# Bias of the item projection moved from TensorE to VectorE, with reordered first loads, late row loads and first outputs, in a graph layer followed by a mixture of experts

## The edit

- The bias is copied to all 128 partitions of the weight array. TensorE no longer adds it; a new VectorE pass `h_add` adds it from PSUM into `h_sum` in SBUF, from which `h_high` and `h_low` then read. The bias preparation on VectorE (`bias_parts`) is gone.
- The weights are the first transfer, with a semaphore of their own (`wgt_in`). The constants come at chunk 3 and the x rows at chunk 4 of the first row block. A small ScalarE operation stands before the wait for the weights, and `h_high` follows the split of a chunk.
- The page addresses of eight late loads (experts 0 and 1) are read into registers ahead of the waits, the empty tails of experts 4 to 7 are filled later, and stores of y are moved around them.
- The first result (s = 0) is turned and written earlier: ahead of softmax on VectorE, ahead of `down(1)` on TensorE, and ahead of the last scatter on GpSimd.
- In the last two row blocks the norm, its transposes and the first expert's weights change place by a few chunks.

```diff
-            sp.dma_start(cst[:], const).then_inc(consts_in, 16)
-            sp.dma_start(wgt[:], weights).then_inc(consts_in, 16)
+            sp.dma_start(wgt[:], weights).then_inc(wgt_in, 16)
...
                 for c in range(FULL):
-                    if first and c == 0:
-                        load_item(0)
-                        load_item(1)
-                    elif first and c % 2 == 1 and unit_of(c) + 1 < UNITS:
-                        load_item(unit_of(c) + 1)
+                    if c == (4 if first else 0):
+                        for p in PARTED:
+                            sp.dma_start(xin[par][p], x_v[u, p]).then_inc(x_full[par], 16)
+                    if first:
+                        if c == 3:
+                            sp.dma_start(cst[:], const).then_inc(consts_in, 16)
+                        if c <= 2:
+                            load_item(c)
+                        elif c % 2 == 1 and unit_of(c) + 1 < UNITS:
+                            load_item(unit_of(c) + 1)
...
             store_y(0)
-            store_y(1)
             wait_alone(sp, tail_ready, 1)
             for e in range(SOON):
                 fill_tail(e, tails_soon)
+            store_y(1)
+            sp.wait_ge(pages_ready, 1)
+            pages = [(e, g, b, page_of(e, b)) for e in range(2) for g in (2, 3) for b in range(GFIRST[g], GFIRST[g] + GROUPS[g], PAIR)]
             store_y(2)
+            sp.wait_ge(tails_soon, 16 * SOON)
+            sp.wait_ge(scattered[1], 16 * TJ * NB // 2)
+            for e, g, b, page in pages:
+                load_at(page, e, g, b, PAIR)
+            store_y(3)
+            load_pairs(2, (2, 3))
+            store_y(4)
+            load_pairs(3, (2, 3))
+            store_y(5)
             for e in range(SOON, E):
                 fill_tail(e, tails_set)
-            sp.wait_ge(pages_ready, 1)
-            sp.wait_ge(tails_soon, 16 * SOON)
-            sp.wait_ge(scattered[1], 16 * TJ * NB // 2)
-            for e in range(SOON):
-                load_pairs(e, (2, 3))
-                if e >= 1:
-                    store_y(2 + e)
-            sp.wait_ge(tails_set, 16 * (E - SOON))
...
                     split_high(u, c)
-                    if first and unit_of(c + 1) > unit_of(c):
-                        h_high(unit_of(c + 1))
+                    if first and c <= 2:
+                        h_high(c)
+                    elif first and c % 2 == 0:
+                        h_high(c // 2 + 1)
...
-            act.wait_ge(consts_in, 32)
             act.wait_ge(set_up, 1)
-            h_high(0)
+            nc.scalar.activation(warm[:], eps[:], ACT.Copy)
+            act.wait_ge(wgt_in, 16)
...
+            def h_add(k):
+                dve.wait_ge(h_made, k + 1)
+                _, n = unit_tiles(k)
+                rows = P if k < UNITS else RS
+                bias = wgt[0:rows, BITEM:BITEM + D].unsqueeze(1).to_broadcast([rows, n, D])
+                nc.vector.tensor_tensor(h_sum[k % 2][0:rows, 0:n * D].rearrange("p (k d) -> p k d", d=D),
+                                        ps_h[k % 2][0:rows, 0:n * D].rearrange("p (k d) -> p k d", d=D), bias, ALU.add).then_inc(h_added, 1)
...
                 for c in range(FULL):
                     split_low(u, c)
-                    if first and unit_of(c + 1) > unit_of(c):
-                        h_low(unit_of(c + 1))
-                    if c == 2:
+                    if first and c <= 2:
+                        h_low(c)
+                    elif first and c % 2 == 0:
+                        h_low(c // 2 + 1)
+                    if first and c <= 1:
+                        h_add(c + 1)
+                    elif first and c % 2 == 1 and (c + 3) // 2 <= UNITS:
+                        h_add((c + 3) // 2)
+                    if first and c == 9:
+                        constants()
+                    if c == (12 if first else 2):
                         stats_1(u, par)
...
             x_low(3)
+            result(0)
             softmax(v)
...
-                    pe.wait_ge(hlo_ready, k - 1)
+                    pe.wait_ge(h_added, k - 1)
...
-                if k == 0:
-                    pe.wait_ge(b_ready, 1)
-                nc.tensor.matmul(ps_h[k % 2][0:rows, 0:n * D], ones_b[0:PARTS, 0:rows], b_rows[:].rearrange("p k d -> p (k d)")[:, 0:n * D],
-                                 start=True, stop=False)
...
-                    if first and c % 2 == 1 and unit_of(c) + 1 <= UNITS:
-                        make_h(unit_of(c) + 1)
+                    if first and c in (1, 2):
+                        make_h(c + 1)
+                    elif first and c % 2 == 1 and (c + 5) // 2 <= UNITS:
+                        make_h((c + 5) // 2)
...
             up(2)
+            turn_y(0)
             down(1)
...
-            for v in range(NB):
+            for v in range(NB - 1):
                 scatter(v)
...
-            for s in range(S):
+            write(0)
+            scatter(NB - 1)
+            for s in range(1, S):
                 write(s)
```

More of the change, by code:

```diff
@@ L31 @@
 RS = 3 * STACK
-PARTS = 3
 HT = 4
@@ L111, in wait_alone @@
             engine.compute_val(value)
-        engine.wait_ge(consts_in, 32)
+        engine.wait_ge(consts_in, 16)
         engine.wait_ge(semaphore, value)
@@ L135, in program @@
         ones_b = sb("ones_b", [P, P], bf16)
+        warm = sb("warm", [P, 1])
         tri_b = sb("tri_b", [P, P], bf16)
@@ L178, in program @@
             a_rest = sb("a_rest", [RS, U], f32r)
[L179 to L182, removed]
+            h_sum = [sb(f"h_sum{i}", [P, HT * D]) for i in range(2)]
             xin = [sb(f"xin{i}", [TP, TJ, D]) for i in range(2)]
@@ L263, in program @@
         placed, summed, set_up = sem("placed"), sem("summed"), sem("set_up")
-        b_step, b_ready = sem("b_step"), sem("b_ready")
+        h_added = sem("h_added")
         ROUTE_STEPS = 17
@@ L296, in finished @@
         def finished(s):
-            return [s - 3] if s < NEAR else [s - 3, s - 2] if s == NEAR else [s - 2]
+            return [] if s == 3 else [s - 3] if s < NEAR else [s - 3, s - 2] if s == NEAR else [s - 2]
         def landed(e, g):
@@ L325, in body @@
                     sp.wait_ge(xn1_ready, u - 1)
-                for p in PARTED:
-                    sp.dma_start(xin[par][p], x_v[u, p]).then_inc(x_full[par], 16)
                 for c in range(FULL):
-                    if first and c == 0:
-                        load_item(0)
-                        load_item(1)
-                    elif first and c % 2 == 1 and unit_of(c) + 1 < UNITS:
-                        load_item(unit_of(c) + 1)
+                    if c == (4 if first else 0):
[8 more added lines that the diff above has]
+                            load_item(unit_of(c) + 1)
                     n = order(u, c)
@@ L351, in body @@
                         for e in range(SOON - 1):
-                            if c == (4, 22, 30)[e]:
+                            if e >= 1 and c == (22, 30)[e - 1]:
                                 load_w(e)
+                    if u == NB - 2 and c == 16:
+                        load_w(0)
                     if c == 23 and u >= 1:
@@ L374, in fill_tail @@
                 n = PAIR if e < SOON else max(GROUPS)
-                sp.wait_ge(consts_in, 32)
+                sp.wait_ge(consts_in, 16)
                 tail = sp.value_load(tail_i[0:1, e:e + 1], min_val=0, max_val=EMPTY - TAIL)
@@ L387, in load_w, with page_of, load_at @@
                 sp.dma_start(w2r[i][:], w2[e].rearrange("(f p) d -> p f d", p=P)).then_inc(w2_full[i], 16)
+            def page_of(e, b):
+                return sp.value_load(page_i[0:1, e, b:b + 1], min_val=0, max_val=EMPTY)
+            def load_at(page, e, g, b, n):
+                sp.dma_start(rows_of(e, b, n), rows_at(page, n)).then_inc(nat_full[e % NATS][g], 16)
             def load_page(e, g, b, n):
-                page = sp.value_load(page_i[0:1, e, b:b + 1], min_val=0, max_val=EMPTY)
-                sp.dma_start(rows_of(e, b, n), rows_at(page, n)).then_inc(nat_full[e % NATS][g], 16)
+                load_at(page_of(e, b), e, g, b, n)
             def load_pairs(e, groups):
@@ L451, in _ @@
                     if s == FIRST[e] - 5:
+                        if e == SOON:
+                            sp.wait_ge(tails_set, 16 * (E - SOON))
                         load_rows(e)
@@ L458, in h_high @@
             def h_high(k):
-                act.wait_ge(h_made, k + 1)
+                act.wait_ge(h_added, k + 1)
                 at, n = unit_tiles(k)
                 rows = P if k < UNITS else RS
-                nc.scalar.activation(h_hi[0:rows, at * D:(at + n) * D], ps_h[k % 2][0:rows, 0:n * D], ACT.Copy).then_inc(hhi_ready, 1)
+                nc.scalar.activation(h_hi[0:rows, at * D:(at + n) * D], h_sum[k % 2][0:rows, 0:n * D], ACT.Copy).then_inc(hhi_ready, 1)
             def split_high(u, c):
@@ L526, in body @@
                             std_2(u - 1)
```

(46 more changed lines are left out.)

## What the kernel has to compute

```python
def _L0_gnn_ref(user_feat, item_feat, adj, W_item, b_item, W_user, b_user):
    h = item_feat @ W_item.T + b_item            # (10000, 128)
    b = user_feat @ W_user.T + b_user
    return jax.nn.relu(adj @ h + b)              # adj (10000, 10000)

def _L0_ffn_ref(h, gate_w, gate_b, w1, b1, w2, b2):    # E = 8, D = 128, F = 512
    logits = x @ gate_w + gate_b
    probs = jax.nn.softmax(logits, axis=-1)
    idx = jnp.argmax(probs, axis=-1)             # top 1
    prb = jnp.take_along_axis(probs, idx[:, None], axis=1)[:, 0]
    pos = (jnp.cumsum(one_hot, axis=0) * one_hot).sum(-1).astype(jnp.int32) - 1
    kept = pos < C                               # C = 1563
    buf = jnp.zeros((E, C, D)).at[idx, pos_safe].set(x, mode='drop')
    hmid = jax.nn.relu(jnp.einsum('ecd,edf->ecf', buf, w1) + b1[:, None, :])
    ybuf = jnp.einsum('ecf,efd->ecd', hmid, w2) + b2[:, None, :]
    y_tok = ybuf[idx, pos_g] * (prb * kept)[:, None]
    return jnp.nan_to_num(y, nan=0.0, posinf=10000.0, neginf=-10000.0)

x = x + _L0_gnn_ref(_layernorm(x), item_feat, adj, W_item, b_item, W_user, b_user)
x = x + _L0_ffn_ref(_layernorm(x)[None], gate_w, gate_b, w1, b1, w2, b2)[0]
```

## Where the time went without the edit

| | |
|---|---|
| profiled execution | 1366.93 us (span 1365.0 us) |
| busy: PE, DVE, ACT, POOL | 98%, 88%, 74%, 18% |
| granted TensorE clock, mean | 0.995 |
| HBM traffic | 341 GB/s over the span |
| low part of a chunk (VectorE, L662) | 780 times, mean 1193 ns |
| low part of an h unit (VectorE, L652) | 20 times, mean 677 ns |
| high part of a chunk (ScalarE, L469) | 780 times, mean 1037 ns |
| TensorE waits for VectorE's low parts (L998) | 4.3 us in total |
| TensorE waits for late rows (L1045, nat_b) | 4.2 us, once |

### Its profile

The page is one execution under the profiler, slowest core; times in us unless marked ns, Lnnn a source line. Parts: engine busy times, 40 slices in busy tenths (PEclk is TensorE's granted clock), DMA queues, the critical chain, the costliest instruction groups (busy, mean ns, idle before and its releaser), DMA issues. The chain is left out here.

```text
span 1365.0 us, 19108 instructions
## 1 busy us (share of the span) xinstructions
PE 1332.6 (98%) x6153; PEld 1082.2 (79%) x6153; DVE 1205.7 (88%) x2167; ACT 1014.5 (74%) x1249; POOL 251.0 (18%) x198
## 2 busy tenths in 40 slices
PE   7999999999999999999999999999999998989996
PEld 5778878788888888878888888888887886878885
DVE  5779999999999999999999999999999999856563
ACT  4667788787887878878788787787877877746663
POOL 0000101101011010110101101011011012066776
PEclk9999999999999999999999999999999999989998
DMA  8899999999999999999999999999999999583551
GB/s 285 309 335 378 367 366 400 365 392 378 371 403 363 395 378 369 400 358 390 380 361 401 359 386 383 371 390 364 373 386 368 389 367 394 148 244 118 163 169 35
DMA packets 174529, 462.43 MB, mean 339 GB/s; under 512 B 27013, under 2 KB 65209, under 8 KB 174428
## 3 DMA queue, kind: packets, MB, share of 16 engines
q1 hardware_dynamic: 160604, 449.32, 88.8%
q0 software_dynamic: 13824, 11.88, 2.9%
HBM read 434.48 MB, written 31.52 MB: 341 GB/s over the span
## 5 line engine op out<-in xcount | busy, mean ns | idle before, releaser
L469 ACT ACTIVATE a_hi<-raw 128x1000 fp32r<-128x1000 f32 x780 | 795.8, 1037 | 203.8 <-PE acc L1000 107.1
L662 DVE TENSOR_TENSOR a_lo<-raw,a_hi 128x1000 fp32r<-128x1000 f32 x780 | 896.5, 1193 | 36.1 <-ACT a_hi L469 31.1
L998 PE MATMUL acc<-a_hi,h_hi 128*128 128x500 f32 x1560 | 627.4, 402 | 4.8 <-DVE a_lo L662 4.3
L999 PE MATMUL acc<-a_lo,h_hi 128*128 128x500 f32 x1560 | 610.4, 391 | 0.0
L1000 PE MATMUL acc<-a_hi,h_lo 128*128 128x500 f32 x1560 | 605.7, 388 | 0.0
L998 PEld LDWEIGHTS acc<-a_hi,h_hi 128*128 128x128 f32 x1560 | 294.2, 189 | 87.4 <-DVE a_lo L662 24.0
L1000 PEld LDWEIGHTS acc<-a_hi,h_lo 128*128 128x128 f32 x1560 | 293.8, 188 | 60.3
L999 PEld LDWEIGHTS acc<-a_lo,h_hi 128*128 128x128 f32 x1560 | 293.5, 188 | 57.2 <-issue 4.4
L1152 POOL DMA_INDIRECT slots<-pay,slot_i x80 | 134.0, 1675 | 967.4 <-DVE slot_i L788 892.8
L1171 POOL DMA_INDIRECT out<-nat_b x64 | 66.3, 1036 | 26.5 <-issue 14.6
L574 ACT ACTIVATE yt<-downs,wgt 128x448 f32<-128x448 f32 (+1 forms) x33 | 19.1, 578 | 62.7 <-PE downs L1108 51.0
(11 more groups left out here) (135 smaller groups left out, 957.1 us busy)
## 6 DMA issues: line engine op xcount, KB each, us to landing
raw<-adj_main SPq DMA_DIRECT2D x780, 500.0 KB, 7.1
y_all<-yt SPq DMA_DIRECT2D x23, 224.0 KB, 2.0
xt<-x_t SPq DMA_DIRECT2D x20, 250.0 KB, 7.0
early<-item_t SPq DMA_DIRECT2D x19, 256.0 KB, 3.8
xin<-x_in SPq DMA_DIRECT2D x20, 224.0 KB
out<-pay SPq DMA_DIRECT2D x20, 224.0 KB
nat_a<-slots SPq DMA_DIRECT2D x16, 225.8 KB, 3.1
nat_b<-slots SPq DMA_DIRECT2D x16, 225.8 KB, 3.5
```

Of the source, the lines that this page charges most:

```text
L469: nc.scalar.activation(a_hi[n % SPLIT][:], raw[n % RAW][:], ACT.Copy).then_inc(hi_ready, 1)
L662: nc.vector.tensor_tensor(a_lo[n % SPLIT][:], raw[n % RAW][:], a_hi[n % SPLIT][:].bitcast(f32), ALU.subtract).then_inc(lo_ready, 1)
L998: nc.tensor.matmul(acc[par], wh, hi, start=(t == 0), stop=False)
L999: nc.tensor.matmul(acc[par], wh, lo, start=False, stop=False)
```

## Measured

New time over old: 0.9871, so faster.

The kernel takes 1349.32 us (median of 4 runs, 1346.46 to 1353.65) where the kernel before takes 1367.88 us (4 runs): 18.6 us less, a ratio of 0.9871 with a 95% interval of 0.9839 to 0.9903. The range of the prediction (1348.5 to 1361 us) holds it, 0.8 us from its fast end; the forecast gain was 13 us. The profiled execution took 1346.46 us, with a span of 1344.7 us, 20.3 us shorter than the profiled span of before.

A forecast was written before the change was run, and what follows sets the result against it. TensorE, busy 98% of the span, was taken to set the time. Opening and units of h (9 us) plus the turn to the experts (4 us net) made 13 us, 1367.7 to 1354.5 us, range 1348.5 to 1361.

The forecast's parts named there:

- The opening: Start of the first row block: TensorE's waits of 3.51 us for bias rows and 1.55 us before the first product go, about 5 us.
- The units of h: First row block: without the 0.38 us bias matmul, some 17 later units each save perhaps 0.2 to 0.25 us, 4 us.
- The turn to the experts: Behind the last row block: earlier, closer loads and a better clock, less the cost of the earlier first output, net 4 us.
- the wait: At the turn: TensorE's 4.15 us wait for late rows shrinks as loads go out 2 to 3 us earlier and closer, 3 us.
- the clock: Behind that wait: granted clock of 0.60 over 6.4 us costs 2.5 us; a shorter gap gives back say 2 us.
- the earlier first output: At the turn, a cost: first result before softmax on VectorE (1.1 us), last scatter behind four GpSimd writes, about 1 us.
- The way to a slower kernel: VectorE limits the first row block (7 us), the 4.15 us wait stays, first result adds 2 us: about 1372 us; slower, chance 0.02.

## Afterwards

### Why the prediction was right in direction and short in size

**Main cause.** Taking the item bias off TensorE is the main cause of the 18.6 us (1367.9 to 1349.3). h, the item projection, is made in the first row block in units of four item tiles, each ahead of two chunks of products; before, each unit began with a bias matmul. With a bias matmul of zeros put back ahead of each unit, and nothing else changed but the setting of these zeros, the kernel took 1356.4 us and the first row block ended 8.7 us later (92.1 instead of 83.4 us). With the bias left out of the kernel before, and nothing else changed, it took 1357.5 us instead of 1368.4, and the first row block ended 12.6 us earlier (85.3 instead of 97.9): 3.4 us at the front, where TensorE no longer waited for bias rows that VectorE prepared, and 9.2 us in the units.

**The opening, forecast at 5 us: the size held, partly by luck.** The waits for the bias rows (3.51 us) and for the first chunk (1.55 us) were added up, and both are gone. The first product starts at 9.24 instead of 14.88 us, 5.6 us earlier. But a wait of 2.21 us for the second load of items took their place, which the forecast did not have; the first wait became 1.06 us shorter (4.11 instead of 5.17 us), and 1.7 us of work, the first bias matmuls among it, no longer stands ahead of the first product. With the matmuls back, the first row block still ends 5.8 us earlier than before (92.1 against 97.9), so the time at the front does reach the end of the row block. The order of the transfers is little of it: with the old order the first product came 2.0 us later and the row block ended 0.5 us later. What the small ScalarE operation and the new order of the split bring by themselves was not tried.

**The units of h, forecast at 4 us: the term that was mis-sized.** The prediction let each unit win only 0.2 to 0.25 us, because it put VectorE at 3.7 us a unit with the added pass, just under TensorE's 3.8. Its own figures do not give this: a unit that falls from 4.15 to 3.8 us wins 0.38 us, 6.5 us over 17 units, and the cut to 4 us had no row behind it. Both sides were off besides.
- VectorE: the 3.7 us was a sum of durations. Successive VectorE instructions overlap in the profile by about 0.08 us each; the same four passes repeat every 3.43 us. VectorE is full, 20.00 of 20 us late in the row block, but does not hold the units at 3.7 us.
- TensorE: the bias matmul was taken at 0.38 us, its listed duration. From the last product before it to the first product behind it, it cost 0.51 us (1.55 against 1.04 us), and the unit went from 4.15 to 3.62 us. A bias matmul of 8 columns instead of 512 still cost 0.31 us and ended the first row block at 87.7 us, so three fifths of the price is not columns.
- Measured for the term: 8.7 us with the matmul alone, 9.2 us in the kernel before, where 4 us was forecast. These 4.7 to 5.2 us are most of the 5.6 us by which the times beat the forecast. The profiles beat it by 7.3 us, 2.2 of them in the 19 other row blocks.

The Trainium skill, "TensorE: Matmul & The Clock Gate", section "Wait — 56ns, not 53.3ns?", gives 215.7 ns from start to start for matmuls of 512 columns at 2.4 GHz in a back-to-back stream. The difference between the wide and the narrow bias matmul agrees with it (0.51 - 0.31 = 0.20 us for 504 columns); the products here are some 8% slower (0.227 us for 500 columns, where an estimate from the page's figure is 0.211). The 0.31 us that is left is not in that figure.

**The turn to the experts, forecast at 4 us net: right in the sum, by two terms that were both too small.** Behind the last row block TensorE waits for the late rows, which can be loaded only after the last scatter. Undoing the whole turn brought the stretch from the last row block to the end from 188.2 back to 192.0 us (191.8 before).
- The forecast took 3 us for the wait and 2 us for the clock. The wait for late rows fell from 4.15 to 1.10 us (3.05 us). The granted clock, 0.60 over 6.4 us behind the long wait, stayed at 1.00 behind the short one; 0.40 x 6.4 = 2.6 us.
- The loads were forecast to go out 2 to 3 us earlier. Counted from the last row block's last product they start only 1.2 us earlier (30.9 us behind it before, 29.7 us after), and 2.7 us earlier (28.2 us) once the first output is back in its old place; and eight go out in 4.33 us instead of 8.93.
- Against it stood about 1 us for the earlier first output. With that output in its old place and the loads kept, the stretch took 185.5 us in one profile: the early output costs 2.7 us. TensorE waits 1.37 us for the row counts, 0.25 us without it, and the 1.10 us for late rows is gone as well. The forecast put this down to VectorE and to GpSimd, where the last scatter now stands behind four output writes. The trace shows VectorE alone: it waits 1.24 us for the turned output and works 1.13 us on it ahead of the softmax, so that row counts and last scatter come 1.6 us later, while GpSimd is done with the four writes 1.07 us before the scatter starts.
- So loads and addresses are worth about 6.3 us (191.8 to 185.5), and 2.7 us of that is given back. The runs' times alone would not show it (1351.2, 1349.3 and 1346.7 us, the last a single run).

**The way to a slower kernel, that the added pass makes VectorE the limit of the first row block, came about in two units only.** TensorE stood 0.87 us between 40 and 60 us, waiting for low parts, and two units took 4.07 and 4.48 us instead of 3.62, 1.3 us in all; for one of them ScalarE's high part had come late. The other units were not lengthened, since 3.43 us of VectorE stands against 3.62 us of TensorE. The rest of that way, the 4.15 us wait kept whole, did not come about either.

The forecast's sum is 0.2 us off in itself: 13 us from 1367.7 are 1354.7, not 1354.5.

What stays open: 2.2 us of the profiled difference lies in the 19 other row blocks, whose length varies by 2.8 us over eight profiles of kernels that are almost alike there, so nothing is read into it. Nor was the height of the bias matmul, 3 partitions, tried without its other traits.

### What to carry to other kernels

Price a small instruction in a full engine's stream by the starts around it, with it and without it, not by its own duration: here a listed 0.38 us cost 0.51 us, while four VectorE passes listed with 3.75 us took 3.43 us. A bias that is constant over the rows was cheaper here as one more pass of an engine with some room than as a tiny matmul in a TensorE-bound stretch, and can be elsewhere if that engine's pace, taken from start to start, stays below TensorE's. And when one change moves several things at a handover, try them apart in the trace: here the early first output took back 2.7 of 6.3 us while the total still came out faster.

### What the runs showed of the hardware that was not expected

- A bf16 matmul of 3 partitions and 8 columns between fp32 matmuls of 128 partitions cost TensorE 0.31 us, in three steps of about 0.1 us: into it, through it and out of it. With 512 columns it cost 0.51 us. Two bf16 matmuls of 125 partitions and 8 columns between the same products cost 0.08 us together by the same measure, so the type alone is not it.
- VectorE instructions of 0.7 to 1.2 us on different tiles overlapped by about 0.08 us in the records, even with semaphore waits on other engines between them, so that a full VectorE ran 9% faster than the sum of its durations (3.75 against 3.43 us).
- A TensorE wait of 1.10 us left the granted clock at 1.00, and waits of 4.15 and 4.3 us were followed by 0.60 and 0.62 over the next 6.4 and 6.3 us. In the kernel before, the granted clock was 0.50 (1.2 GHz) in each microsecond from 1211 to 1214 and 1.00 (2.4 GHz) again from 1215 on; TensorE was busy from 1209.66 on.
- The first products of the kernel after started 0.42 us apart (9.80 to 11.47 us) and the later ones 0.23 us, while the profile gives a granted clock of 1.00 for both: the pace of the starts shows what that figure does not.
